# Second attention: fp32 exponentials and values into eight fp32 products a head pair

### What does this kernel compute?

```python
    def _L2_xattn_ref(latents, context, ln_l_w, ln_l_b, ln_c_w, ln_c_b, Wq, Wkv, Wo, bo):
        ...
        lat = layernorm(latents, ln_l_w, ln_l_b)
        ctx = layernorm(context, ln_c_w, ln_c_b)
        q = (lat @ Wq).reshape(b, n, H, D).transpose(0, 2, 1, 3)
        kv = ctx @ Wkv
        k, v = jnp.split(kv, 2, axis=-1)
        k = k.reshape(b, s, H, D).transpose(0, 2, 1, 3)
        v = v.reshape(b, s, H, D).transpose(0, 2, 1, 3)
        scale = D ** (-0.5)
        attn = jnp.einsum('bhnd,bhsd->bhns', q, k) * scale
        attn = jnp.clip(attn, -11.0, 11.0)
        attn = jax.nn.softmax(attn, axis=-1)
        out = jnp.einsum('bhns,bhsd->bhnd', attn, v)
        out = out.transpose(0, 2, 1, 3).reshape(b, n, INNER)
        return out @ Wo + bo
    ...
    x = x + jnp.tanh(g_xattn[2]) * _L2_xattn_ref(_layernorm(x, axis=-1), ctx_1024, ...)
    x = x + jnp.tanh(g_ffn[2]) * _L2_ffn_ref(_layernorm(x, axis=-1), ...)
```

### What does the change do?

The fp16 halves of the exponentials (PH, PL) and of the values (VH, VL) go, and with them the step p and the step v_low. The values, with their column of ones, are one fp32 tile V1, written by ScalarE. The av step multiplies the clipped fp32 exponentials EF by V1: eight fp32 products of 65 columns a pair in place of 24 fp16 ones. EF has six slots instead of four; ScalarE's exponentials wait for the av that last read a slot. In the list, av and heads of pair j now stand in iteration j, turn_o of j-1 and proj of j-2, and the loop has one iteration less. The hunks left out rename the semaphores and the tile in the memset of the ones and in the bank table.

```diff
@@ -116,8 +116,7 @@
 HU = 2
 NU = E * M1 // HU
 NH = 6
-NS = 4
-NPR = 6
+NS = 6
 NR = 3
 
 
...
@@ -152,8 +151,8 @@
     o += [("logits0", 0), ("route", "0"), ("k", 1), ("lora_scale", 0), ("k_low", 1)] + both("lora") + both("base0")
 
     o += both("add_base0") + [("k", 2), ("norm", "a1"), ("k_low", 2), ("norm_end", "a1")]
-    o += [("norm", "f1"), ("k", 3), ("k_low", 3), ("norm_end", "f1"), ("v", 0), ("v_low", 0), ("v", 1)] + turn("f1")
-    o += [("logits1", 0), ("v_low", 1), ("route", "1"), ("h", 0), ("h", 1), ("h", 2)]
+    o += [("norm", "f1"), ("k", 3), ("k_low", 3), ("norm_end", "f1"), ("v", 0), ("v", 1)] + turn("f1")
+    o += [("logits1", 0), ("route", "1"), ("h", 0), ("h", 1), ("h", 2)]
 
 
     fill = [pieces(6 + 2 * e, min(8 + 2 * e, len(PIECES))) for e in range(E)]
...
@@ -163,11 +162,11 @@
 
     o += [("v", 2), ("v", 3), ("k3", 0), ("v3", 0), ("add_o", E - 1)]
 
-    o += [("norm", "a2"), ("v_low", 2), ("norm_end", "a2"), ("v_low", 3)] + turn("a2") + [("k3_low", 0), ("v3_low", 0), ("bq", 0)] + [("q", 0), ("q", 1), ("s", 0), ("e", 0)]
-    for j in range(NJ + 3):
-        o += [("q", j + 2)] * (j + 2 < NJ) + [("p", j)] * (j < NJ) + [("s", j + 1), ("e", j + 1)] * (j + 1 < NJ)
-        o += [("av", j - 1), ("heads", j - 1)] * (0 <= j - 1 < NJ) + [("turn_o", j - 2)] * (0 <= j - 2 < NJ)
-        o += [("proj", j - 3)] * (0 <= j - 3 < NJ)
+    o += [("norm", "a2"), ("norm_end", "a2")] + turn("a2") + [("k3_low", 0), ("v3_low", 0), ("bq", 0)] + [("q", 0), ("q", 1), ("s", 0), ("e", 0)]
+    for j in range(NJ + 2):
+        o += [("q", j + 2)] * (j + 2 < NJ) + [("s", j + 1), ("e", j + 1)] * (j + 1 < NJ)
+        o += [("av", j), ("heads", j)] * (j < NJ) + [("turn_o", j - 1)] * (0 <= j - 1 < NJ)
+        o += [("proj", j - 2)] * (0 <= j - 2 < NJ)
         o += weight_ops(3) + [("m3", 0)] * (j == 4) + [("turn_w", j - 5)] * (5 <= j < 8)
 
     o += added("add_proj", "f2") + [("norm", "f2"), ("norm_end", "f2"), ("quant_x", 0)] + turn("f2")
...
@@ -350,7 +349,7 @@
         RT, LG3 = sb("route_small", [P, 8, TT], F32), sb("logits3_exp_out", [P, TT, E], F32)
         XMAX, XSCALE = sb("fp4_x_max", [P, TT, D // FB], F32), sb("fp4_x_scale", [P, TT, D // FB], F32)
 
-        VH, VL = sb("values_one_hi", [P, TT, H2, HD + 1], F16), sb("values_lo", [P, TT, H2, HD], F16)
+        V1 = sb("values_one", [P, TT, H2, HD + 1], F32)
         KTH, KTL = sb("keysT_hi", [P, NJ, T], F16), sb("keysT_lo", [P, NJ, T], F16)
         K3H, K3L, M3H, M3L = (sb(n, [P, T], F16) for n in ("keys3T_hi", "keys3T_lo", "query_keys3_hi", "query_keys3_lo"))
         BQH, BQL = sb("query_bias3_hi", [P, P], F16), sb("query_bias3_lo", [P, P], F16)
...
@@ -374,7 +373,6 @@
             return v
 
         EF = area([NS, 2 * T], F32)
-        PH, PL = area([NPR, 2 * T], F16), area([NPR, 2 * T], F16)
         Q2H, Q2L = area([NR, T], F16), area([NR, T], F16)
         OF = area([2, T], F32)
         OTH, OTL = area([NR, T], F16), area([NR, T], F16)
...
@@ -510,10 +508,6 @@
                     _, c, n = PIECES[k]
                     pool.wait_ge(piece_high, k + 1)
                     g.tensor_tensor(WL[:, c:c + n], STAGE[:, c:c + n], WH[:, c:c + n], ALU.subtract).then_inc(piece_low_pool, 1)
-                if step == "p":
-                    u = 2 * k
-                    pool.wait_ge(EV["p_high"], u + 1)
-                    g.tensor_tensor(PL[:, u % NPR, :], EF[:, u % NS, :], PH[:, u % NPR, :], ALU.subtract).then_inc(EV["p_low_pool"], 1)
 
         @block.scalar
         def _(act):
...
@@ -599,7 +593,7 @@
                     high(("lora", k), WTH[0:ER, k * P:(k + 1) * P], "lora_high", rows=slice(0, ER))
                 if step == "v":
                     h = k % 2 * (H2 // 2)
-                    high(("v", k), VH[:, k // 2, h:h + H2 // 2, 0:HD], "v_high",
+                    high(("v", k), V1[:, k // 2, h:h + H2 // 2, 0:HD], "v_ready",
                          src=lambda b: b[:, :].rearrange("p (h d) -> p h d", d=HD))
                 if step == "k":
                     high(("k", k), KTH[:, 2 * k:2 * k + 2, :], "k_high", src=lambda b: b[:, :].rearrange("p (a t) -> p a t", t=T))
...
@@ -620,16 +614,9 @@
                 if step == "e":
                     for u in (2 * k, 2 * k + 1):
                         if u >= NS:
-                            act.wait_ge(EV["p_low_dve" if u % 2 else "p_low_pool"], (u - NS) // 2 + 1)
+                            act.wait_ge(filled["av"], (u - NS) // 2 + 1)
                         b = until_filled(act, "s", (k, u % 2))
                         a.activation(EF[:, u % NS, :], b[:, :], ACT.Exp).then_inc(EV["p_exp"], 1)
-                if step == "p":
-                    for u in (2 * k, 2 * k + 1):
-                        if u >= NPR:
-
-                            act.wait_ge(filled["av"], (u - NPR) // 2 + 1)
-                        act.wait_ge(EV["p_clipped"], u + 1)
-                        a.copy(PH[:, u % NPR, :], EF[:, u % NS, :]).then_inc(EV["p_high"], 1)
                 if step == "turn_o":
                     if k >= NR:
 
...
@@ -940,11 +927,6 @@
                     i.then_inc(EV["base0_added"], 1)
                     if k == TT - 1:
                         dve.wait_ge(EV["base0_added"], TT)
-                if step == "v_low":
-                    h = k % 2 * (H2 // 2)
-                    q = slice(h, h + H2 // 2)
-                    low(("v", k), VL[:, k // 2, q, :], VH[:, k // 2, q, 0:HD], "v_low", "v_high", k + 1,
-                        src=lambda b: b[:, :].rearrange("p (h d) -> p h d", d=HD))
                 if step == "k_low":
                     q = slice(2 * k, 2 * k + 2)
                     low(("k", k), KTL[:, q, :], KTH[:, q, :], "k_low", "k_high", k + 1,
...
@@ -965,10 +947,6 @@
 
                         dve.wait_ge(EV["p_exp"], u + 1)
                         V.tensor_scalar(EF[:, u % NS, :], EF[:, u % NS, :], exp(11.0), exp(-11.0), ALU.min, ALU.max).then_inc(EV["p_clipped"], 1)
-                if step == "p":
-                    u = 2 * k + 1
-                    dve.wait_ge(EV["p_high"], u + 1)
-                    V.tensor_tensor(PL[:, u % NPR, :], EF[:, u % NS, :], PH[:, u % NPR, :], ALU.subtract).then_inc(EV["p_low_dve"], 1)
                 if step == "heads":
                     b = until_filled(dve, "av", k)
                     v = b[:, 0:TT * 2 * (HD + 1)].rearrange("p (a c) -> p a c", c=HD + 1)
...
@@ -1246,18 +1224,15 @@
                                     fill(z, "s", (k, g))
                 if step == "av":
                     if k == 0:
-                        pe.wait_ge(EV["v_low"], 2 * TT)
-                    pe.wait_ge(EV["p_low_pool"], k + 1)
-                    pe.wait_ge(EV["p_low_dve"], k + 1)
+                        pe.wait_ge(EV["v_ready"], 2 * TT)
+                    pe.wait_ge(EV["p_clipped"], 2 * k + 2)
                     b = until_free("av", k)
                     for q in range(TT):
                         for g in range(2):
-                            o, h, u = (q * 2 + g) * (HD + 1), 2 * k + g, (2 * k + g) % NPR
+                            o, h, u = (q * 2 + g) * (HD + 1), 2 * k + g, (2 * k + g) % NS
                             for i in range(TT):
                                 c = slice(i * T + q * P, i * T + (q + 1) * P)
-                                mm(b[:, o:o + HD + 1], PH[:, u, c], VH[:, i, h, :], start=i == 0, stop=False)
-                                mm(b[:, o:o + HD], PH[:, u, c], VL[:, i, h, :], start=False, stop=False)
-                                z = mm(b[:, o:o + HD + 1], PL[:, u, c], VH[:, i, h, :], start=False, stop=i == TT - 1)
+                                z = mm(b[:, o:o + HD + 1], EF[:, u, c], V1[:, i, h, :], start=i == 0, stop=i == TT - 1)
                     fill(z, "av", k)
                 if step == "turn_o":
                     pe.wait_ge(EV["heads_out"], k + 1)
```

More of the change, by code:

```diff
@@ L217, in tiles_of @@
     if step == "v":
-        return [(("v", k), ("v_low", k + 1))]
+        return [(("v", k), ("v_ready", k + 1))]
     if step == "k":
@@ L406, in flamingo_core @@
             "route_diff", "route_exp", "lora_scaled", "lora_high", "lora_low", "base0_added", "logits1_read",
-            "v_high", "v_low", "k_high", "k_low", "gelu", "expert_added",
-            "q_high", "q_low", "p_exp", "p_clipped", "p_high", "p_low_dve", "p_low_pool", "heads_out", "oT_high", "oT_low", "projected", "proj_added",
+            "v_ready", "k_high", "k_low", "gelu", "expert_added",
+            "q_high", "q_low", "p_exp", "p_clipped", "heads_out", "oT_high", "oT_low", "projected", "proj_added",
             "rows_quantized", "turned_w_high", "turned_w_low", "x_quantized", "tanh2", "g2_used", "u2_used", "h_quantized",
@@ L490, in _ @@
                 g.memset(IOTA[:, e:e + 1], float(e))
-            g.memset(VH[:, :, :, HD:HD + 1], 1.0).then_inc(EV["constants"], 1)
+            g.memset(V1[:, :, :, HD:HD + 1], 1.0).then_inc(EV["constants"], 1)
             pool.wait_ge(EV["constants"], 1)
```

### What does the profiler show before the change?

One profiled execution on the slowest core, in us unless ns is written; L12 is line 12 of the kernel. 1 busy time (PEld: TensorE's weight loads), 2 busy tenths in 40 slices (PEclk: granted clock), 3 DMA queues, 4 the chain that ended last, 5 costly groups with the idle time before them and its releaser, 6 DMA issues.

```text
span 159.8 us, 2534 instructions; the slowest of 8 cores (157.6 to 159.8 us)
## 1 busy us (share of the span) xinstructions
PE 106.2 (66%) x857; PEld 76.3 (48%) x857; DVE 109.4 (68%) x364; ACT 74.4 (47%) x180; POOL 22.0 (14%) x42
## 2 busy tenths in 40 slices
PE   0132691796999999999667789967126048455863
PEld 0020440463888888888333666855013036233342
DVE  2265757779506548688856899996776975575773
ACT  3157751325696556530769899981012020311540
POOL 3114531011000000000102342430100001001000
PEclk9999998559599999999969999999957655955899
DMA  5899999920000000000000000000000000000001
GB/s 84 183 298 306 350 316 336 309 108 2 4 0 0 0 4 0 0 0 0 2 0 4 0 4 0 4 2 4 0 0 0 2 0 0 0 0 0 4 0 33
DMA packets 3280, 9.42 MB, mean 59 GB/s; under 512 B 500, under 2 KB 1140, under 8 KB 3268
## 3 DMA queue, kind: packets, MB, share of 16 engines
q1 hardware_dynamic: 3268, 9.26, 19.4%
HBM read 9.13 MB, written 0.13 MB: 58 GB/s over the span
## 4 chain that ended last, share of the span: by engine, by line
PE 37%; DVE 36%; issue 9%; ACT 7%; DMA 4%; POOL 3%; SPq 1%; POOLq 0%; DVEq 0%; ACTq 0%
PE bank L1216 11%; PE bank L1224 10%; DVE experts L971 5%; PE bank L1114 4%; DMA weights_stage<-weights_dram 4%; PE bank L1100 4%; DVE experts L967 3%; PE bank L1106 3%; PE bank L1102 2%; PE bank L1101 2%; POOL rstd L500 2%; DVE experts L977 2%; DVE experts L695 2%; DVE stats L703 1%; DVE normed L803 1%
## 5 line engine op out<-in xcount | busy, mean ns | idle before, releaser
L613 ACT ACTIVATE hidden<-bank,vectors 128x256 f32<-128x256 f32 x32 | 13.4, 471 | 11.5 <-PE bank L1216 11.2
L1114 PE MATMUL bank<-identity,normed 128*128 128x128 f32 x14 | 4.6, 401 | 21.4 <-DVE normed L803 15.4
L819 DVE TENSOR_TENSOR weights_lo<-weights_stage,weights_hi 128x512 f16<-128x512 f32 (+4 forms) x14 | 7.9, 582 | 15.6 <-ACT weights_hi L536 15.4
L500 POOL TENSOR_TENSOR rstd<-var_eps,minus_half 128x2 f32<-128x2 f32 x8 | 5.6, 697 | 90.2 <-DVE var_eps L784 51.3
L1224 PE MATMUL bank<-experts,hidden 128*128 128x128 f32 x128 | 17.8, 282 | 0.0
L1216 PE MATMUL bank<-qT_affine,experts 128*128 128x256 f32 x64 | 17.4, 421 | 0.0
L527 ACT ACTIVATE experts<-bank 128x256 f16<-128x256 f32 (+3 forms) x24 | 9.5, 405 | 15.5 <-PE bank L1114 14.0
L1224 PEld LDWEIGHTS bank<-experts,hidden 128*128 128x128 f32 x128 | 16.1, 191 | 1.0
L1114 PE MATMUL bank<-identity,experts 128*128 128x128 f32 x36 | 8.0, 331 | 11.7 <-DVE experts L726 7.0
L1216 PEld LDWEIGHTS bank<-qT_affine,experts 128*128 128x128 f32 x64 | 12.8, 209 | 2.2
L1114 PEld LDWEIGHTS bank<-identity,normed 128*128 128x128 f32 x14 | 2.3, 164 | 23.7 <-DVE normed L803 10.0
(11 more groups left out here) (269 smaller groups left out, 302.2 us busy)
## 6 DMA issues: line engine op xcount, KB each, us to landing
experts<-experts_dram SPq DMA_DIRECT2D x8, 512.0 KB, 12.8
weights_stage<-weights_dram SPq DMA_DIRECT2D x2, 640.0 KB, 19.8
weights_stage<-weights_dram SPq DMA_DIRECT2D x2, 512.0 KB, 7.8
weights_stage<-weights_dram SPq DMA_DIRECT2D x1, 580.0 KB, 20.5
fp_weight_rows<-fp_rows_dram SPq DMA_DIRECT2D x1, 576.0 KB, 17.7
weights_stage<-weights_dram SPq DMA_DIRECT2D x1, 424.0 KB, 6.0
weights_stage<-weights_dram SPq DMA_DIRECT2D x1, 320.0 KB, 19.6
bias_rows<-bias_rows_dram SPq DMA_DIRECT2D x1, 131.2 KB
```

Source lines behind the costliest of these rows:

```text
L500: g.tensor_tensor(dst[:, :], var[:, :], MHALF[:, :], ALU.pow).then_inc(EV["rstd_ready"], 1)
L613: z = a.activation(HF[:, k % NH, i * T:(i + 1) * T], b[:, i * T:(i + 1) * T], ACT.Gelu, bias=VEC[:, m:m + 1], scale=1.0)
L1114: i = nc.tensor.transpose(b[0:rows, n * P:(n + 1) * P], src, IDENT[:, :])
```

### What were the times without the change?

| what | value |
|---|---|
| time, median of 3 | 162.36 us |
| the profiled execution: time, span of its slowest core | 161.59 us, 159.8 us |
| busy share of the span: TensorE, VectorE, ScalarE, GpSimd | 66%, 68%, 47%, 14% |
| the attention's loop in the chain of waits: first exponentials, first addition of the projection | 84.02 us, 111.89 us |
| VectorE busy in 96 to 99 us, ScalarE, TensorE | 2.97, 2.86, 3.00 us |
| ScalarE's casts to fp16 (L632), 128x512, mean | 619 ns |
| GpSimd's low halves (L516), 128x512, mean | 1160 ns |
| granted TensorE clock, 84 to 87 us, and 87 to 111 us | 0.92, 1.00 |

### Faster or slower?

New time over old: 1.0433, so slower.

The changed kernel takes 168.82 us, the median of 4 runs (168.72 to 168.91), against 161.9 us (161.11 to 162.71) for the kernel before: ratio 1.0433, 95% interval 1.0373 to 1.0494. It is slower by 6.9 us, where a gain of 5.5 us was forecast.

A forecast was written before the change was run, and what follows sets the result against it. VectorE was taken to bound the loop, with TensorE next. Gains of 2.6 us from pair to pair, 2.0 at the head and 0.9 at the end summed to 5.5 us, giving 156.9 us, range 154.6 to 159.6.

The forecast's parts named there:

- That VectorE bounded the loop and TensorE would be next: Second attention's loop over eight head pairs: VectorE sets 2.82 us a pair; relieved to near 1.8, it leaves TensorE as bound.
- TensorE's work beside the value products: In each 2.82 us pair of the loop, TensorE works at most about 2.4 us, about 0.7 of it on value products.
- The shorter head of the loop: Loop start: first value product can start near 85.6 us instead of after the first low half near 87.7, gaining 2.0 us.
- the work ahead of the loop and behind it would not change: Outside the loop: removed low halves of the values were hidden, worth nothing; everything behind 111.89 us shifts unchanged.
- The relief of VectorE and ScalarE: In the loop: VectorE loses its low half, 1.1 us a pair, leaving near 1.8; ScalarE loses two casts a pair.
- the price of the fp32 products: Loop's value products: eight fp32 products at 0.07 to 0.14 us each, 0.6 to 1.1 us a pair, likely 0.75.
- the seven steps from pair to pair: In the loop: TensorE needs about 2.45 us a pair, 0.37 less than now, times seven, gaining 2.6 us.
- light last pairs: End of the loop: light last pairs and a ring one iteration shorter together gain 0.9 us.
- scaling by columns: Value products: from 0.136 us each at 128 columns, the estimate for 65 columns was 0.07 to 0.14 us.
- The way to the other side that the prediction named: Value products: fp32 weight loads not hidden, 0.25 us each, 2.0 a pair; 166 us; slower by over 1% given 0.04.

### Why was the prediction wrong?

The main cause of the slower time is the fp32 value products. Eight of them take 1.93 us of TensorE a head pair at full clock, against about 0.7 us for the 24 fp16 products they replace. On some cores (two in the traced execution) they also ran at half clock for 11 to 13 us, and the slowest core sets the time. With the value products alone put into fp16, everything else of the change kept, the kernel took 153.36 us instead of 168.82.

- **That VectorE bounded the loop and TensorE would be next: right.** VectorE bound it, at 2.82 us a pair, and TensorE had slack. After the change VectorE waits and TensorE is the chain. The prediction's estimate of TensorE's work beside the value products, 2.4 - 0.7 = 1.7 us a pair, was also good: at full clock the pairs come 92.72 to 96.30 = 3.58 us apart, of which 1.93 are value products, which leaves 1.65.
- **The shorter head of the loop, put at 2.0 us: right.** The first value product no longer waits for the halves. It started 88.00 - 84.02 = 4.0 us after the first pair's scores before, and starts 82.84 - 80.94 = 1.9 us after them now.
- **That the work ahead of the loop and behind it would not change: right to within 1 us.** The first score products start at 79.8 to 82.5 us over the cores before and at 79.5 to 82.4 after, so the low halves of the values had cost nothing. From the first addition behind the loop to the end of the span it is 47.9 us on the slowest core before and 48.7 after.
- **The relief of VectorE and ScalarE was real, but TensorE had no room for it.** With eight fp16 value products in place of the fp32 ones, the pairs came 2.03 us apart instead of 2.82, and the kernel gained 8.8 us on the one before (153.36 against 162.12 us, the median of its 19 executions beside that run). Part of that is owed to 16 products fewer a pair, so it is no clean measure of the relief.
- **The failed step: the price of the fp32 products, put at 0.07 to 0.14 us each and 0.75 us a pair; it measured 0.24 and 1.93.** By that price a pair would need 2.45 us of TensorE, and the seven steps from pair to pair would be 2.6 us shorter. At full clock they were 3.5 us longer (from the first value products to the last pair's, 82.84 to 106.45 against 88.00 to 108.07 us). From there to the first addition it took 4.8 us against 3.8, where 0.9 us less had been put at light last pairs. Less the 2.1 us gained at the head, that is the 2.5 us by which the loop grew at full clock. The price was taken from a group of the trace "x8, 1.09 us" for 128 columns, read as eight products. But each fp32 product stands in the trace as two records. The experts' down products show this before the change: 8 experts x 2 token tiles x 4 row blocks are 64 calls, and the page of the profile counts x128. So 1.09 us was the price of four products, 0.27 us each, and eight would have been 2.2 us a pair at 128 columns.
- **The second error in the same step: scaling by columns.** From 128 to 65 columns a pass went only from 1.09 / 8 = 0.136 to 1.93 / 16 = 0.121 us. With the products cut to 33 columns, half of each head's output left out, it took 1.90 / 16 = 0.119. So at this width the cost doesn't hang on what is streamed. The likely cause is the weight load of 128 columns, twice a product, but no run changed the load alone. The fp16 products didn't bear this cost: with 65 columns and a new load each they start 0.03 us apart. The Trainium skill, page "TensorE: Matmul & The Clock Gate", section "Weight-path perf modes — Fast Weight Load (FWL) and DoubleRow", says that the fast weight load, a quicker way to load the weights, is on for 128 weights unless their type is FP32. The trace agrees in so far as an fp16 record takes 0.03 us and an fp32 one 0.12.
- **What the clock did was not in the sum.** Ahead of the loop, where TensorE was busy for 1.4 to 2.6 of 4 us (76 to 80 us), its clock fell on all eight cores before and on seven after the change. The kernel before had it back within 7 us on every core. In the changed kernel it was back 0.2 to 1.5 us before the first fp32 value product on five cores, and stayed. On the other two it was still at half when those products began, and stayed at half until 95.0 and 96.5 us, with TensorE busy in every microsecond from 84 us on; the loop of the slowest took 36.4 us against 30.4 at full clock. The prediction's sum has no term for this: it prices every product at full clock. Twelve fp16 products of 512 columns put into the gaps, which nobody reads, kept all eight cores at full clock through the loop in the profiled execution, and the time fell from 168.82 to 163.02 us; in the kernel before they changed nothing (161.4 us, ratio 0.9974, interval 0.9921 to 1.0027). So 5.8 of the 6.9 us lost are the clock, and the rest, 1.1 us by this count and 1.6 to 2.0 us against the kernel before with the same filling, is the longer passes less the gain on VectorE and at the head.
- **The way to the other side that the prediction named**, fp32 weight loads that don't hide behind 65 columns, had nearly the right price (0.25 us a product, 2.0 us a pair; measured 0.24 and 1.93). It was given a chance of 0.04. Its 166 us lies near the 168.82 measured partly by luck: with the clock held full the time was 163.02 us, 3 us under it, and the 5.8 us of the clock were not in it.
- **That the new order or the six slots of exponentials would stall the loop** fell with the fp16 version: same order, same slots, 19.5 us of loop against 27.9 before.

What stays open: why the clock stays down. The traces show that with 65 columns it stayed down on just the two cores where the fp32 products began before it was back. With fp16 products in their place four cores were in the same position, and their clock rose within 1.1 us. The width matters as well: on core 6 of the changed kernel the experts' fp32 products of 256 columns, ahead of this attention, also began at half clock (0.50 from 40 to 43 us), and it was 1.00 from 44 us on. With 33 columns the three cores that began at half stayed there for 18 to 33 us, and a fourth, which began at full clock, lost it 1.6 us later and kept the half clock nearly to the loop's end (181.8 us of span). One observation doesn't fit fp32 value products as the whole reason. It is one of ten executions of the kernel before with the same twelve products added: two of its cores, with fp16 value products, had a mean clock of 0.80 and spanned 164.7 and 163.7 us, though where in the span it was low isn't known. Wider value products were not tried, nor a fix that keeps fp32 precision.

### What carries over to other kernels?

Before pricing fp32 products by a group of the trace, divide the records by the calls in the source: here a product was two records, each with a weight load of its own, so eight fp32 products cost nearly three times what 24 fp16 ones did (1.93 against 0.7 us). Don't scale such a price down with the columns: a record took 0.136 us with 128 columns, 0.121 with 65 and 0.119 with 33. When a change makes TensorE's work slower per record right behind an idle gap, look at the granted clock of every core, since it can stay low on some and the slowest sets the time.

### What did the runs show of the hardware that was not expected?

- Busy time in the records doesn't bring the full clock back by itself: TensorE was busy in each microsecond from 84 to 96 us on core 1, at a granted clock of 0.50, with fp32 records 0.225 us apart (3.60 / 16).
- The granted clock is each core's own, so that one execution has cores at either level in the same stretch (0.50 on core 1 and 1.00 on core 2, 80 to 96 us): cores 0 and 1 spanned 166.2 and 166.9 us and cores 2 to 7 159.8 to 162.5. With the value products cut to 33 columns the spread was 160.9 to 181.8 us.
- Five cores whose clock came back 0.2 to 1.5 us before the first fp32 value product (65 columns) kept it through the loop; the two that began these products at half clock stayed there for 11 and 13 us. FP32 products of 256 columns that began at half clock, on core 6 at 40 us, had it back by 44 us.
- Adding 2.6 us of useless fp16 products (12 x 0.216) to the busiest engine made the changed kernel 5.8 us faster.
- At half clock an fp32 record of 65 columns took 0.225 us against 0.121, a factor of 1.87, so nearly all of its cost follows TensorE's clock.
